# Graph attention: statistics a graph ahead, normalisation on ScalarE, and a new order of each engine's jobs

### What does this kernel compute?

```python
def _L0_gnn_ref(feats, adj_mat, fc_w, fc_b, q_w, q_b, k_w, k_b, fp_w, fp_b):   # feats = layernorm(x)
    feat_proj = (feats @ fc_w + fc_b).reshape(bs, n, HEADS, dim).transpose(0, 2, 1, 3)
    q = feat_proj @ q_w + q_b
    k = feat_proj @ k_w + k_b
    logits = q + jnp.swapaxes(k, -1, -2)
    masked = logits + (1.0 - adj_mat[:, None]) * NEG
    masked = jax.nn.leaky_relu(masked, negative_slope=0.01)
    attn = jax.nn.softmax(masked, axis=-1)
    out = attn @ feat_proj
    out = out.transpose(0, 2, 1, 3).reshape(bs, n, HEADS * dim)
    out = out @ fp_w + fp_b + feats
    return jax.nn.sigmoid(out)
...
x = x + _L0_gnn_ref(_layernorm(x, axis=-1), adj, ...)
```

### What was edited?

VectorE computes the statistics of graph b+2 in the turn of graph b; GpSimd makes from them the scale and the shift; ScalarE normalises graph b+1 at the start of turn b. ScalarE also sums the features while it moves the transposes (`accum_out`), writes the keys' column of `value` and does the second half of the sigmoid, all of which VectorE did. The queries' logits go to rows 32 to 39 of the keys' bank, so that the feature transposes and logits need no bank of the adjacency's. Features are transposed behind head 0, the logits follow head 1, the maximum and the adjacency's transposes head 2, the degrees head 3. Ahead of the first graph, statistics and adjacency come before the products of the weight matrices, and ScalarE copies the value matrix. GpSimd still adds every head's share; its wait for its own last addition moves to ahead of the next one. The diff, cut to its core:

```diff
             def prepare(b):
                 pool.wait_ge(var_ready, b + 1)
-                nc.gpsimd.tensor_tensor(rstd[:], mv[:, :, 1], neg_half[:, 0:T], ALU.pow).then_inc(rstd_ready, 1)
+                if later(b):
+                    pool.wait_ge(xn_ready, b)
+                nc.gpsimd.tensor_tensor(neg_mean[:], mv[:, :, 0], neg_one[:], ALU.mult)
+                chain.link(nc.gpsimd.tensor_tensor(rstd[:], mv[:, :, 1], neg_half[:, 0:T], ALU.pow))
+                nc.gpsimd.tensor_tensor(shift[:], neg_mean[:], rstd[:], ALU.mult).then_inc(rstd_ready, 1)
...
+            def turn(b, s):          # GpSimd
+                for h in range(H):
+                    collect(b, h, s)
+                    if h == 4 and is_before(b, B - 2):
+                        prepare(b + 2)
...
+            def normalise(b):        # ScalarE
+                act.wait_ge(rstd_ready, b + 1)
+                if later(b):
+                    act.wait_ge(xnT_pe, b)
+                    act.wait_ge(small_used, b)
+                for it in range(T):
+                    m = nc.scalar.activation(xn[:, it, :], x_all[:, b * T + it, :], ACT.Identity, scale=rstd[:, it:it + 1],
+                                             bias=shift[:, it:it + 1])
+                m.then_inc(xn_ready, 1)
...
+                nc.scalar.activation(xnT, bank_t[0][:, :], ACT.Copy, accum_out=xsum[:, 0:1]).then_inc(xnT_ready, 1)
...
+                nc.scalar.activation(value[:, b % 2, :, :, D], kd[:], ACT.Exp, scale=SLOPE)
...
+                nc.scalar.activation(sig, sig, ACT.Identity, scale=0.5, bias=half[:, 0:1]).then_inc(sig_ready, 1)
...
             def turn(b):             # ScalarE
-                if not last:
-                    stage0(b + 1)
+                if more:
+                    normalise(b + 1)
                 if later(b):
                     collect(b - 1, H - 1)
-                if not last:
-                    stage1(b + 1)
+                if more:
+                    move_x(b + 1)
                 collect(b, 0)
+                if more:
+                    cast(b + 1)
+                collect(b, 1)
                 if later(b):
                     finish(b - 1)
-                collect(b, 1)
-                if not last:
-                    stage3(b + 1)
+                collect(b, 2)
+                if more:
+                    keys(b + 1)
                     queries(b + 1)
-                collect(b, 2)
+                    move_adj(b + 1)
                 for h in range(3, H - 1):
                     collect(b, h)
-                    if not last:
+                    if more:
                         values(b + 1, h - 3)
...
             def turn(b):             # TensorE
                 for h in range(H):
-                    if h >= 4:
+                    more = is_before(b, B - 1)
+                    if h >= 4 and more:
                         values(b + 1, h - 4)
                     attend(b, h)
-                    if h == 0:
-                        stage1(b + 1)
-                    if h == 1:
-                        stage2(b + 1)
-                    if h == 2:
-                        stage3(b + 1)
+                    if h == 0 and more:
+                        turn_x(b + 1)
+                    if h == 1 and more:
+                        logits(b + 1)
+                    if h == 2 and more:
+                        spread_max(b + 1)
+                        turn_adj(b + 1)
+                    if h == 3 and more:
+                        degrees(b + 1)
...
             def turn(b):             # VectorE
-                for h in range(1, H + 1):
-                    last = isinstance(b, int) and b == B - 1
-                    if h < H:
-                        weights(b, h)
-                    elif not last:
+                more = is_before(b, B - 1)
+                for h in range(H):
+                    if h == 3 and more:
+                        key_gap(b + 1)
+                    if h < H - 1:
+                        weights(b, h + 1)
+                    elif more:
                         weights(b + 1, 0)
-                    if h == 1 and not last:
-                        stage0(b + 1)
-                    collect(b, h - 1)
-                    if h == 2 and not last:
-                        stage2(b + 1)
-                    if h == 3 and not last:
-                        stage3(b + 1)
-                    if h == 4 and later(b):
+                    if h == 2 and more:
+                        key_max(b + 1)
+                    if h == 3 and later(b):
                         leave(b - 1)
+                    if h == 4 and more:
+                        begin_sum(b + 1)
+                    if h == 5 and is_before(b, B - 2):
+                        statistics(b + 2)
+                    collect(b, h)
```

More of the change, by code:

```diff
@@ L133, in gat_layer @@
     rstd = sb("rstd", [P, T])
+    neg_one = sb("neg_one", [P, T])
+    neg_mean = sb("neg_mean", [P, T])
+    shift = sb("shift", [P, T])
+    half = sb("half", [P, 1])
     wait_spot = sb("wait_spot", [P, 1])
@@ L137, in gat_layer @@
     kmax_all = sb("kmax_all", [P, H])
-    relu_b = sb("relu_b", [H, 1])
+    QROW = 32
+    q_rows = slice(QROW, QROW + H)
+    relu_b = sb("relu_b", [QROW + H, 1])
     kd = sb("kd", [P, T, H])
@@ L146, in gat_layer @@
     value = sb("value", [P, 2, T, H, D + 1])
-    q_relu = sb("q_relu", [H, N])
-    q_exp = sb("q_exp", [H, N])
+    q_relu = sb("q_relu", [QROW + H, N])
+    q_exp = sb("q_exp", [QROW + H, N])
     share = sb("head_share", [P, 2, T, D])
@@ L166, in gat_layer @@
     w_done = sem("w_done")
+    value_w_ready = sem("value_w_ready")
     vec_chain = sem("gat_vec_chain")
     pool_chain = sem("gat_pool_chain")
[L169 removed]
     var_ready = sem("var_ready")
@@ L176, in gat_layer @@
     xnT_ready = sem("xnT_ready")
-    k_pe = sem("k_pe")
+    logit_pe = sem("g_logit_pe")
     kdiag_ready = sem("kdiag_ready")
     kmax_pe = sem("kmax_pe")
+    deg_pe = sem("deg_pe")
     kd_ready = sem("kd_ready")
@@ L194, in gat_layer @@
     tanh_ready = sem("tanh_ready")
+    sig_ready = sem("sig_ready")
     x1_ready = sem("x1_ready")
@@ L207, in gat_layer, with is_before @@
     x_in = t["x"].rearrange("b (t p) d -> b p t d", p=P)
+    def is_before(b, last):
+        return not isinstance(b, int) or b < last
     with nc.Block() as block:
@@ L250, in _ @@
             nc.gpsimd.memset(neg_half[:], -0.5)
+            nc.gpsimd.memset(neg_one[:], -1.0)
+            nc.gpsimd.memset(half[:], 0.5)
             nc.gpsimd.memset(ones[:], 1.0).then_inc(const_ready, 1)
@@ L265, in collect, with cast @@
                     pool.wait_ge(small_used, b + 1)
+                else:
+                    pool.wait_ge(acc_ready, b * H + h)
                 nc.gpsimd.tensor_tensor(acc[:, s], acc[:, s], share[:, h % 2], ALU.add).then_inc(acc_ready, 1)
-                pool.wait_ge(acc_ready, b * H + h + 1)
+            def turn(b, s):
[3 more added lines that the diff above has]
+                        prepare(b + 2)
             prepare(0)
+            prepare(1)
+            start = chain.k
             with pool.Fori(0, B // 2 - 1) as pair:
                 for s in range(2):
[L272 to L278, removed]
+                    chain.turn(start, pair * 2 + s, 1)
+                    turn(pair * 2 + s, s)
+            turn(B - 2, 0)
+            turn(B - 1, 1)
         @block.scalar
         def _(act):
-            def stage0(b):
+            def cast(b):
                 act.wait_ge(in_ready, (b + 1) * 32)
@@ L285, in stage0, with move_x, move_adj @@
                     act.wait_ge(adjT_pe, b * 2)
-                nc.scalar.activation(adj_bf[:], adj_in[:], ACT.Copy).then_inc(adj_cast, 1)
-            def stage1(b):
+                nc.scalar.activation(adj_bf[:], adj_in, ACT.Copy).then_inc(adj_cast, 1)
+            def normalise(b):
[7 more added lines that the diff above has]
+                m.then_inc(xn_ready, 1)
+            def move_x(b):
+                act.wait_ge(xnT_pe, b + 1)
+                if later(b):
+                    act.wait_ge(kmax_pe, b)
+                nc.scalar.activation(xnT, bank_t[0][:, :], ACT.Copy, accum_out=xsum[:, 0:1]).then_inc(xnT_ready, 1)
+            def move_adj(b):
                 for i in range(2):
@@ L330, in finish @@
                 act.wait_ge(acc_ready, (b + 1) * H)
-                nc.scalar.activation(sig[:], acc[:, b % 2], ACT.Tanh, scale=0.5).then_inc(tanh_ready, 1)
+                if later(b):
+                    act.wait_ge(x1_ready, b)
+                nc.scalar.activation(sig, acc[:, b % 2], ACT.Tanh, scale=0.5).then_inc(tanh_ready, 1)
+                act.wait_ge(tanh_ready, b + 1)
+                nc.scalar.activation(sig, sig, ACT.Identity, scale=0.5, bias=half[:, 0:1]).then_inc(sig_ready, 1)
             def turn(b):
-                last = isinstance(b, int) and b == B - 1
-                if not last:
-                    stage0(b + 1)
```

(203 more changed lines are left out.)

14 lines of the change are left out of this document (5 added, 9 removed).

### What does the profiler show before the change?

One profiled execution on the slowest core, in us unless ns is written; L12 is line 12 of the kernel. 1 busy time (PEld: TensorE's weight loads), 2 busy tenths in 40 slices (PEclk: granted clock), 3 DMA queues, 4 the chain that ended last, 5 costly groups with the idle time before them and its releaser, 6 DMA issues. The chain is left out here.

```text
span 2545.0 us, 45716 instructions
## 1 busy us (share of the span) xinstructions
PE 2138.5 (84%) x14131; PEld 1365.0 (54%) x14131; DVE 1673.7 (66%) x3981; ACT 1138.7 (45%) x2538; POOL 726.1 (29%) x637
## 2 busy tenths in 40 slices
PE   5998998899897519956569999999999999999983
PEld 3777777777776417743334444444444444444441
DVE  3787787787788730027755777767777776767762
ACT  3454455445443204424425555544455454545551
POOL 0222222222223561037500232323222222222223
PEclk8999999999999559976769999999999999999995
DMA  3122122122211113211011111101111110111100
GB/s 112 56 83 79 54 79 81 55 77 67 71 54 60 61 57 126 84 43 31 17 32 33 33 37 37 36 15 29 37 32 37 37 37 16 27 37 33 36 6 9
DMA packets 86128, 123.49 MB, mean 49 GB/s; under 512 B 22997, under 2 KB 47705, under 8 KB 85977
## 3 DMA queue, kind: packets, MB, share of 16 engines
q1 hardware_dynamic: 77656, 107.32, 14.7%
q0 software_dynamic: 5248, 13.64, 1.7%
q10 hardware_dynamic: 3072, 0.53, 0.1%
HBM read 70.32 MB, written 19.14 MB: 35 GB/s over the span
## 5 line engine op out<-in xcount | busy, mean ns | idle before, releaser
L1811 ACT ACTIVATE a_prob<-banks,exp_scale 128x512 f32<-128x512 f32 x640 | 429.3, 686 | 451.7 <-PE banks L1899 298.5
L2074 DVE TENSOR_REDUCE a_top<-banks 128x1 f32<-128x384 f32 (+3 forms) x704 | 416.3, 636 | 174.1 <-PE banks L1958 169.2
L443 PEld LDWEIGHTS banks<-value,weight 128*128 128x128 f32 x4096 | 493.4, 200 | 57.4 <-issue 49.1
L443 PE MATMUL banks<-value,weight 128*128 (+1 forms) x4096 | 503.6, 284 | 17.4 <-DVE weight L543 15.5
L543 DVE SCALAR_TENSOR_TENSOR weight<-q_row,k_steep,adjT 128x512 f32<-128x512 f32 x512 | 448.2, 935 | 14.1 <-issue 8.1
L266 POOL TENSOR_TENSOR acc<-acc,head_share 128x512 f32<-128x512 f32 x128 | 187.3, 1464 | 518.3 <-ACT head_share L325 515.5
L1899 PE MATMUL banks<-q,k 98*128 98x512 f16 x640 | 248.6, 390 | 27.1 <-issue 13.7
L1956 PE MATMUL banks<-k,q 96*128 96x512 f16 (+3 forms) x1024 | 256.6, 308 | 12.7 <-DMA k<-k_lo 4.8
L325 ACT ACTIVATE head_share<-banks,rden 128x128 f32<-128x128 f32 x512 | 145.1, 365 | 203.7 <-DVE rden L554 203.7
L1916 PE MATMUL banks<-a_prob,a_v 128*32 128x512 f32 x1280 | 185.9, 655 | 24.1 <-ACT a_prob L1811 22.4
L1779 POOL TENSOR_TENSOR r<-s,neg_half 128x16 f32<-128x16 f32 x32 | 93.0, 2905 | 374.2 <-DVE s L2026 374.2
(11 more groups left out here) (306 smaller groups left out, 3273.4 us busy)
## 6 DMA issues: line engine op xcount, KB each, us to landing
q_row<-q_spread SPq DMA_DIRECT2D x128, 256.0 KB, 3.5
room<-in_adj_dram SPq DMA_DIRECT2D x16, 1024.0 KB, 5.7
q<-q_hi SPq DMA_DIRECT2D x128, 128.0 KB, 2.3
q<-q_lo SPq DMA_DIRECT2D x64, 128.0 KB, 2.3
expert_in<-zero SPq DMA_DIRECT2D x8, 640.0 KB, 6.3
rows<-expert_in SPq DMA_DIRECT2D x8, 640.0 KB, 4.0
expert_out<-y POOLq DMA_DIRECT2D x8, 640.0 KB, 3.2
x_all<-in_x_dram SPq DMA_DIRECT2D x16, 256.0 KB, 2.9
```

The lines of the kernel that those rows point to most:

```text
L443: m = nc.tensor.matmul(bank_o[h % 2][:, it // 2, it % 2, :], weight[:, h % 2, jt, it * P:(it + 1) * P], value[:, b % 2, jt, h, :], start=( ...
L1811: nc.scalar.activation(prob[:, prob_slot(par, g), n, :], score_bank(g, n), ACT.Exp, scale=exp_scale[:, 0:1]).then_inc(prob_ready, 1)
L2074: nc.vector.tensor_reduce(top[:, sc, n, experts[0]:experts[-1] + 1], ps[:, 0:width].rearrange("p (e k) -> p e k", e=len(experts)), AX, ALU ...
```

### What were the times without the change?

| | |
|---|---|
| median of 3 runs | 2541.81 us (2540.73 to 2551.7) |
| the profiled execution: time, span of its trace | 2546.61 us, 2545.0 us |
| graph attention in the trace | 0 to about 818 us |
| 200 to 500 us: busy PE, DVE, ACT, POOL | 266.00, 231.64, 145.32, 77.68 us |
| mean granted PE clock, 200 to 500 us | 0.95 |
| whole span: busy PE, DVE, ACT, POOL | 84%, 66%, 45%, 29% |

### Did it help?

New time over old: 0.9719, so faster.

The changed kernel takes 2474.89 us (median of 4 runs, 2469.82 to 2475.45) against 2544.11 us before: ratio 0.9719, 95% interval 0.9693 to 0.9746. The profiled execution has a span of 2472.9 us. The whole gain lies in the graph attention: its last write of `x_all` ends at 746.4 us instead of 817.6, which is 71.2 us earlier; what follows takes 1726.5 us, before 1727.4.

A forecast was written before the change was run, and what follows sets the result against it. TensorE sets the attention stage's time, with waits: a turn falls from 49.61 to 42.8 us, 102 us over 15 turns, plus 8 us at the start: 2542 - 110 = 2432 us; predicted 2435 us, range 2408 to 2475.

The forecast's parts named there:

- TensorE's wait for the normalised features: Graph attention: TensorE stands still 4.07 us of a turn for VectorE's statistics and normalisation; the change removes this.
- what the sum left of a turn: Attention turn: 49.61 - 4.07 - 2.41 - 0.90 = 42.2 us, with new small waits 42.8 us; gain 6.8 us a turn.
- 0.6 us of new small waits: Attention turn: allowance because a head's four weights (3.7 us) about equal a head's matmuls on TensorE.
- its slowed clock: Head behind the long wait: 6.24 us against 3.83, so 2.41 us more, read as the clock falling in the pause.
- VectorE did keep up: Attention turn: VectorE, 77% busy, about 38 us of a turn, must keep up; it loses normalisation and feature sum.
- the weights would stay at 0.935 us an instruction: VectorE's weights in attention: length stays 0.935 us an instruction, as GpSimd still adds beside them.
- The start of the stage: Before the first weights, which began at 49.63 us: 8 us less, with adjacency and statistics ahead of the weight matrices.
- The way in which it could have failed: ScalarE hands every head over about 1 us late, eight waits a turn: about 2545 us; within 0.5% 0.04, slower 0.02.

### Why was the prediction right, and where it was off?

The forecast was 2435 us, range 2408 to 2475, and faster with a chance of 0.94. The kernel took 2474.89 us against 2544.11: the way and the mechanism were right, but the gain was 69 us and not the 107 of the forecast. That the time lies in the range, 0.11 us inside its edge, is luck; one of the four runs took 2475.45 us.

**The main cause is the end of TensorE's wait for the normalised features.** Before, TensorE stood still for 57.0 us in 14 turns, because VectorE computed statistics and normalisation only when TensorE already asked for them. Behind one of these pauses, of 4.07 us, the granted clock was 0.50, and the head behind each of the 14 pauses took 4.63 to 6.25 us instead of 3.83. With the changed order the wait is gone. When the normalisation alone was put back behind the first head, and all else kept the new order, TensorE waited 62.6 us again, a turn took 48.53 us (before 48.46) and the kernel 2541.84 us, 0.9961 of the kernel before. With the features a graph ahead as the only change to the kernel before, a turn took 45.01 us.

**The step that failed is what the sum left of a turn: every other product at its old length and "0.6 us of new small waits", 42.8 us.** A turn took 44.16 us. The waits were not the fault, but the degrees were (16 products of one column that count each node's neighbours), which the sum carried over at their old 0.54 us. What was not seen is that the order put them straight behind a wait for the adjacency's copy. In the loop each of them has an address instruction of its own in the trace (224 for the 224 products). Before, 14 of a turn's 16 had run when the first product started at 263.27 us, beside the head's and the logits' products; in the changed kernel, straight behind the wait at 594.62 us, one had. The products took 2.10 us instead of 0.54, and behind them the granted clock fell to 0.50 in 10 of the 14 passes of the loop, whose value products took 3.06 to 3.66 us instead of 1.98: those turns were 45.0 us long instead of 43.3. Both together are 14 x 1.55 + 10 x 1.7 = 39 us, nearly all of the 40 us between forecast and time. With the degrees moved behind the first value products they took 0.89 us, the clock stayed at 1.00, a turn took 41.78 us and the kernel 2433.92 us (ratio 0.9549); with their addresses made constant and their place kept they took 0.55 us, and a turn 41.49 us.

**A turn was measured at one of the longer ones.** The sum started at 49.61 us; the mean of 14 turns before is 48.46. Most of the difference lies in the head behind the wait: the sum put 2.41 us for its slowed clock, and the mean of the 14 is 1.53. Over 15 turns that is an error of 17 us in the expected gain. A turn that came to 41.78 us instead of 42.8, once the degrees were out of the way, made 15 us of it good. That the kernel then took 2433.92 us, within 2 us of the forecast, is thus in part two errors that cancel.

**VectorE did keep up**, as the forecast said: TensorE waited for weights 13.4 us in the whole stage, 15.5 before. The allowance of 0.6 us for such waits in a turn was of the right size: one of 0.89 us stands behind the feature transposes. That the weights would stay at 0.935 us an instruction did not hold: they took 1.005 us, as more of them were long (124 of 512 took 1.75 us or more, 96 before), each beside one of GpSimd's additions.

**The start of the stage was right in size**: 8 us were forecast; the first head's products begin at 46.17 us instead of 56.14, 10 us earlier.

**The way in which it could have failed did not come.** ScalarE, with more work than before, was feared to hand over every head 1 us late. In the changed kernel, the list of TensorE's waits from 49 us to the end of the stage has none on ScalarE's shares; what TensorE waited for ScalarE is 3.3 us in all, for the adjacency's copies.

### What carries over to other kernels?

When jobs are reordered, look at what stands behind each wait: here 16 short products with addresses that depend on the loop took 2.10 us straight behind their wait, and 0.89 us with 1.88 us of other products that take the same wait in between. Take the length of a turn, and the price of a slowed clock, over many turns, not from one. Here a TensorE pause of some 4 us cost its own length and, behind it, 1.5 us more at half clock, while behind the pauses of 0.89 us a head took its 3.83 us; an engine that has slack can prepare its input a turn ahead.

### What did the runs show of the hardware that was not expected?

- 16 products of one column took 0.55 us unrolled or with constant addresses, 0.54 us in the loop behind 2.8 us of long products, 0.89 us behind 1.88 us of them, and 2.10 us in the loop straight behind a wait. One such product takes 163 ns by the trace, so with constant addresses 15 starts lie in the remaining 0.39 us, 26 ns from start to start; behind the wait, at 174 ns each, it is 128 ns.
- The clock fell to 0.50 without a pause of more than 0.24 us straight ahead of it, behind 2.1 us of products 128 ns apart, in 10 of 14 passes of the loop (the four value products behind them took 3.06 to 3.66 us; in the other four passes 1.98). In the runs where the degrees took 0.55 or 0.89 us, no pass of the loop showed it. With the normalisation put back late the degrees also took 2.1 us, and only 3 of 14 passes showed a slowdown, a smaller one (2.54 to 2.63 us): what decides between the two outcomes, no run shows.
- VectorE's weight instructions took one of two lengths. In the changed kernel 388 of 512 took 0.72 to 0.76 us and 124 took 1.75 to 1.84 us. Each of the 124 ran beside one of GpSimd's additions, but so did 161 of the short ones, for at least a part of their time; of the 194 that ran while GpSimd executed nothing, none took over 0.76 us. Before, 96 of 512 were long (1.75 to 1.83 us), each beside an addition too, and the mean has risen with their number. Why a long one takes some 1.1 us more, no run shows, as none took the additions away. By line, minimum, median and longest in ns:

```profile
L589 DVE SCALAR_TENSOR_TENSOR weight<-q_row,k_steep,adjT x512: 720/747/1842, 40.8 to 735.7; 128x512 f32<-128x512 f32 x171
```
